# Storing the type codes of a group of edges as 8 rows instead of 1024 single elements

## What was changed

The codes of a group are now kept as one float column per tile, 128 partitions by 8. TensorE turns them into 8 partitions of 128 codes in the bank `ps_p`, ScalarE copies them to `code_rows` in bfloat16, and SyncE stores each half as 4 rows of 128 codes (256 bytes). The priority matmul, which uses the same bank, moves behind the masks of the destination nodes. Bytes and places in DRAM stay as they were.

```diff
-            code = two(sb, st, "b_code", [P, 2, TG], BF16)
+            code = two(sb, st, "b_code", [P, 2 * TG])
+            code_rows = two(sb, st, "b_code_rows", [2 * TG, P], BF16)
...
-                    def codes_of(b, par):
-                        return seq_rows[NTS:NTD + 1, bass.ds(b * BODY + par * GE, GE)].rearrange(
-                            "k (j p) -> p k j", p=P)
+                    def codes_of(b, par, k):
+                        return seq_rows[NTS + k:NTS + k + 1, bass.ds(b * BODY + par * GE, GE)].rearrange(
+                            "k (j p) -> (k j) p", p=P)
...
-                            take(sp, code_ok)
+                            take(sp, code_rows_ok)
                             for k in range(2):
-                                sp.dma_start(codes_of(b, par)[:, k], code[par][:, k], allow_slow_non_contiguous=True)\
+                                sp.dma_start(codes_of(b, par, k), code_rows[par][k * TG:(k + 1) * TG, :])\
                                     .then_inc(code_st[par], 16)
...
-                        if later(b):
-                            dve.wait_ge(code_st[par], 32 * b)
-                        V.tensor_copy(code[par][:], rows[par][:, :, :, D + 1]).then_inc(code_ok, 1)
+                        V.tensor_copy(code[par][:].rearrange("p (k j) -> p k j", k=2), rows[par][:, :, :, D + 1])\
+                            .then_inc(code_ok, 1)
...
                             A.activation(sT[0][:], ps_s[:], ACT.Copy).then_inc(s_copied, 1)
+                        if new:
+                            b, par = new
+                            if later(b):
+                                act.wait_ge(code_st[par], 32 * b)
+                            take(act, code_turned)
+                            A.activation(code_rows[par][:], ps_p[0:2 * TG, 0:P], ACT.Copy).then_inc(code_rows_ok, 1)
+                        if after:
                             take(act, d_turned2)
...
+                    def codes_turned(par):
+                        take(pe, code_ok)
+                        nc.tensor.transpose(ps_p[0:2 * TG, 0:P], code[par][:], ident[:]).then_inc(code_turned, 1)
...
                         if here:
                             take(pe, k_masked, 3)
+                        if new:
+                            codes_turned(new[1])
+                        if here:
                             by_type(ps_m, ra, kT, m_ok)
...
-                        if after:
-                            b, par = after
-                            pe.wait_ge(links_in[par], 32 * b + 32)
-                            nc.tensor.matmul(ps_p[:], pri[:], onehot[par][:], start=True, stop=True).then_inc(pri_ok, 1)
                         if here:
                             take(pe, prod_ok)
                             nc.tensor.matmul(ps_l[:], head_ones[:], prod[:], start=True, stop=True).then_inc(l_ok, 1)
                         if after:
+                            b, par = after
                             take(pe, d_masked, 2)
+                            pe.wait_ge(links_in[par], 32 * b + 32)
+                            nc.tensor.matmul(ps_p[:], pri[:], onehot[par][:], start=True, stop=True).then_inc(pri_ok, 1)
                             by_type(ps_q, wk, dT, q_ok)
```

More of the change, by code:

```diff
@@ L1505, in gnn_kernel @@
                 "got", "norm_st", "code_st", "types_in", "links_in", "x1_in", "x2_st")]
-            (staged, code_ok, var_ok, std_ok, affine, src_normed, dst_normed, s_turned, s_copied, s_masked, d_turned2,
+            (staged, code_ok, code_turned, code_rows_ok, var_ok, std_ok, affine, src_normed, dst_normed, s_turned, s_copied, s_masked, d_turned2,
              d_copied2, d_masked, types_free, q_ok, q_copied, k_ok, k_copied, k_masked, m_ok, prod_ok, l_ok, pri_ok,
@@ L1509, in gnn_kernel @@
              yvar_ok, ystd_ok, yaffine, x2_ok) = [sem(st, f"b_{n}") for n in (
-                "staged", "code_ok", "var_ok", "std_ok", "affine", "src_normed", "dst_normed", "s_turned", "s_copied",
+                "staged", "code_ok", "code_turned", "code_rows_ok", "var_ok", "std_ok", "affine", "src_normed", "dst_normed", "s_turned", "s_copied",
                 "s_masked", "d_turned", "d_copied", "d_masked", "types_free", "q_ok", "q_copied", "k_ok", "k_copied",
@@ L1837, in shares @@
                     def shares(par):
-                        take(pe, es_ok)
                         for j in range(TG):
@@ L1843, in shares @@
                         last.then_inc(es_rows_ok, 1)
-                        take(pe, inv_wide_ok)
-                        turn(ps_a, tiles(inv_wide[:])).then_inc(inv_ok, 1)
+                    def codes_turned(par):
+                        take(pe, code_ok)
+                        nc.tensor.transpose(ps_p[0:2 * TG, 0:P], code[par][:], ident[:]).then_inc(code_turned, 1)
                     def step(i, s):
@@ L1849, in step @@
                         if before:
+                            take(pe, es_ok)
                             shares(before[1])
+                            take(pe, inv_wide_ok)
+                            turn(ps_a, tiles(inv_wide[:])).then_inc(inv_ok, 1)
                         if here:
                             take(pe, k_masked, 3)
+                        if new:
+                            codes_turned(new[1])
+                        if here:
                             by_type(ps_m, ra, kT, m_ok)
```

## The computation

```python
def typed_linear(x, types, W):
    out = jnp.zeros((x.shape[0], W.shape[2]), x.dtype)
    for t in range(W.shape[0]):
        out = jnp.where((types == t)[:, None], x @ W[t], out)
    return out
...
kqv = typed_linear(x, ntype, W_kqv).reshape(n, H, D)
k_e, q_e, v_e = kqv[src], kqv[dst], kqv[src]
kw = edge_typed(k_e, etype, rel_att)
a = (kw * q_e).sum(-1) * rel_pri.T[etype] / jnp.sqrt(jnp.float32(D))
m = edge_typed(v_e, etype, rel_att)
# softmax of a over the edges of one dst, weighted sum of m, typed_linear with W_a, relu
```

## Baseline

| what | value |
|---|---|
| median of 3 runs | 5851.19 us |
| profiled execution | 5810.18 us |
| its span | 5808.4 us |
| busy over the span: PE, DVE, ACT, POOL | 2809.7, 3627.1, 2211.7, 3166.5 us |
| DMA packets in all, of these under 512 B | 996538, 247727 |
| gathers of the attention phase (line 1558) | 400, first and last start at 2913.0 and 4160.4 us |
| stores of the type codes (line 1584) | 100, first and last start at 2926.7 and 4205.6 us |

### Its profile

How to read it: one execution, slowest core, us unless ns; L and a number is a source line. 1 busy time by engine, 2 the same in 40 slices (tenths; PEclk the granted TensorE clock), 3 DMA queues, 4 the chain that set the end, 5 groups by cost and what they waited for, 6 DMA issues and landing times. The chain is left out here.

```text
span 5808.4 us, 69870 instructions
## 1 busy us (share of the span) xinstructions
PE 2809.7 (48%) x12743; PEld 1828.1 (31%) x12743; DVE 3627.1 (62%) x13358; ACT 2211.7 (38%) x4691; POOL 3166.5 (55%) x3076
## 2 busy tenths in 40 slices
PE   0000000376887775555447676777742267772111
PEld 0000000244554553333324344444422245551111
DVE  6767745466887885555446676666656667774333
ACT  0000000255665663333244454554445556662111
POOL 5667347555554546777733232333225557776776
PEclk9755555699999997777768788888765589995555
DMA  4564230122667886666589889999935555663332
GB/s 74 102 126 80 10 8 2 42 76 83 169 168 144 162 154 124 120 119 122 101 68 88 85 86 89 80 92 80 86 69 144 140 144 169 170 167 89 89 91 77
DMA packets 996538, 593.81 MB, mean 102 GB/s; under 512 B 247727, under 2 KB 916053, under 8 KB 996424
## 3 DMA queue, kind: packets, MB, share of 16 engines
q1 hardware_dynamic: 676778, 429.98, 37.5%
q0 software_dynamic: 118400, 109.99, 15.6%
q10 hardware_dynamic: 201296, 53.20, 5.9%
HBM read 416.97 MB, written 264.73 MB: 117 GB/s over the span
## 5 line engine op out<-in xcount | busy, mean ns | idle before, releaser
L1558 POOL DMA_INDIRECT b_rows<-node_ext,b_stage x400 | 405.3, 1013 | 854.3 <-POOLq L78 705.9
L1221 POOL DMA_INDIRECT h_rows<-e_rows,h_stage x400 | 407.0, 1018 | 247.9 <-POOLq L78 112.8
L344 PE MATMUL ps_dh<-dxT,w1s 128*128 128x512 f32 x784 | 451.7, 706 | 87.6 <-PEq L78 87.4
L353 PE MATMUL ps_do<-w2s,dh 128*128 128x128 f32 x3136 | 408.2, 284 | 0.0
L1237 POOL DMA_INDIRECT node_ext<-h_outr,h_stage_add x200 | 318.1, 1591 | 132.3 <-POOLq L78 79.8
L353 PEld LDWEIGHTS ps_do<-w2s,dh 128*128 128x128 f32 x3136 | 370.7, 194 | 48.0 <-issue 48.0
L1475 POOL DMA_INDIRECT m_xs<-x_rows,m_stage x200 | 199.1, 995 | 281.0 <-POOLq L78 237.5
L331 ACT ACTIVATE dh<-ps_dh,b1s 128x512 f32<-128x512 f32 x392 | 268.3, 686 | 201.1 <-ACTq L78 200.8
L320 ACT ACTIVATE dn<-dx,db,dr 128x128 f32<-128x128 f32 x784 | 322.4, 481 | 22.9 <-ACTq L78 22.3
L545 POOL DMA_INDIRECT rec_src<-rb_moved,rb_stage x200 | 198.4, 992 | 192.3 <-POOLq L78 134.6
L1221 POOL DMA_INDIRECT h_rows<-node_ext,h_stage x200 | 199.5, 997 | 158.8 <-POOLq L78 95.0
(11 more groups left out here) (398 smaller groups left out, 9149.9 us busy)
## 6 DMA issues: line engine op xcount, KB each, us to landing
dx<-in_x SPq DMA_DIRECT2D x196, 256.0 KB
out<-dy SPq DMA_DIRECT2D x196, 256.0 KB, 2.1
node_ext<-in_x ACTq DMA_DIRECT2D x50, 1000.0 KB, 8.4
e_rows<-h_outr SPq DMA_DIRECT2D x100, 256.0 KB
h_keep<-keep_src SPq DMA_DIRECT2D x150, 128.0 KB
h_e1r<-e_rows SPq DMA_DIRECT2D x50, 256.0 KB, 4.7
h_e2r<-e_rows SPq DMA_DIRECT2D x50, 256.0 KB, 5.9
src_x<-b_normal SPq DMA_DIRECT2D x50, 256.0 KB
```

Source lines behind the costliest of these rows:

```text
L344: nc.tensor.matmul(ps_dh[c][:], w1s[:, c * D:(c + 1) * D], dxT[s][:], start=True, stop=True)\
L353: last = nc.tensor.matmul(ps_do[:, j * P:(j + 1) * P], dh[s][:, c, j * P:(j + 1) * P], w2s[:, c, :], start=False, stop=(j == TG - 1 and c ...
L1221: gp.indirect_dma_start(rows[s][:, j, :], None, table, bass.IndirectOffsetOnAxis(ap=stage[s][:, j:j + 1], axis=0), bounds_check=bound, oob ...
L1558: gp.indirect_dma_start(rows[par][:, k, j, :], None, node_ext[0:N], bass.IndirectOffsetOnAxis(ap=stage[par][:, k, j:j + 1], axis=0), bound ...
```

## Timing with the edit

Run time went down by 4.4%.

The kernel after took 5579.6 us (median of 4 runs, 5579.06 to 5586.38), against 5835.66 us (4 runs, 5811.2 to 5873.04): a ratio of 0.9559 with a 95% interval of 0.9501 to 0.9616. The profiled executions differ by 5808.4 - 5584.7 = 223.7 us in span.

The account below looks back on a forecast made before the run. The prediction took the store of 1024 two-byte elements, waited for by SyncE, to fill the 26.2 us attention step. Gaining 5 us in 50 steps, 250 us, gave 5851 - 250 = 5601 us; predicted 5600 us, between 5500 and 5700 us.

Parts of the forecast that it names:

- 5 of the 6.7 us: Attention phase: logits started 6.7 us after their matmul ended; about 5 us of this should remain as gain per step.
- The wait of SyncE: Attention phase: SyncE's wait for the store of 1024 two-byte elements fills the step, 21.6 us in the step shown.
- DMA engines "busy all the time" and "free" afterwards: Attention phase: DMA engines busy at 0.93 and 1.01 of capacity; the change frees them for gathers and other loads.
- The added work: On the way to the masks: a small transposition and a small copy, 1 us of a step at most.
- the logits earlier by the 1.12 us: Attention phase: the priority matmul moves behind the logits' matmul, which should start earlier by its 1.12 us.
- the later start: Attention phase: the query matmuls start later because the priority matmul moves; no size given.
- the floor: Attention phase: TensorE's 18.8 us busy per step; reaching it, 7.4 us a step, would give 5480 us, not counted on.
- The strongest way to the other side: Logits' standstill has another cause and stays, added work costs 1 us in 50 steps: 5900 us; slower by over 1%: 0.02.

## Afterwards

### Why the prediction was right, and where its reason was not

**The time.** Forecast were 5600 us in a range of 5500 to 5700 us; the kernel took 5579.6 us (ratio 0.9559, 0.9501 to 0.9616). The store of the codes as single elements did set the length of a step, and the gain was sized at a place where the loss shows, the logits of the attention phase, which stood still behind their matmul. Part of the hit is luck: that 5 of the 6.7 us of one step remain was a choice, and that step was worse than most. From 3100 to 3900 us the waits before the logits (total us, times, longest us) were

```profile
DVE b_lg L1681 <- DVEq L78: 121.4, 25, 10.9
```

which is 4.0 us for each of the 30.5 steps of this stretch.

**The main cause.** Each group's 1024 type codes were written as two-byte elements side by side into two stretches of 1 KB of DRAM, and these writes held up the DMA traffic behind them: for 14 us of the 26.2 us step shown below it crawled. With such a store added to the changed kernel, which nothing reads and nothing but its own buffer waits for, the kernel took 5830.01 us, 1.0026 of the kernel before (0.9996 to 1.0056), against 5579.6 us without. With the same 1024 elements written 512 bytes apart it took 5583.76 us, and written to SBUF 5585.62 us, as without them. So it is not the number of packets and not their size alone, but small writes packed into the same short piece of memory. The change cures it by writing 8 runs of 256 bytes to the same places.

**The wait of SyncE, named as what fills the step: wrong.** The prediction took the 21.6 us between the store of the codes and the load of the types for one wait. In that step of the kernel before, SyncE first waited for normalized rows and issued two stores of them (start us, us, engine, line, operation):

```profile
3631.32 0.37 SPq L1587 DMA_DIRECT2D src_x<-b_normal  x1
3632.72 0.37 SPq L1589 DMA_DIRECT2D x_rows<-b_normal  x1
```

Only the rest, some 13.5 us until 3646.64 us, was for the codes, and that wait was a symptom. With the elements kept and the load of the types no longer waiting for them (it loaded other codes in place of the true ones) the kernel took 5871.99 us, no faster than before (1.0127, 1.0061 to 1.0192). With rows stored and SyncE made to wait 10 us in each step it took 5583.05 us.

**DMA engines "busy all the time" and "free" afterwards: the row was misread.** Their share in the kernel before was 0.93 to 1.01, and the prediction took it for engines at work. Busy time by stretch of the kernel before in one step, whose code stores are issued by 3625.1 us (start:end, length, PE, PEld, DVE, ACT, POOL, PEclk, DMA share, GB/s):

```profile
3626.00:3632.00 6.00, 4.69 (x14) 3.32 (x15) 4.69 (x9) 3.97 (x10) 0.00 (x0) 0.50 0.17 26
3632.00:3646.00 14.00, 13.67 (x54) 7.56 (x52) 5.54 (x26) 5.29 (x10) 7.97 (x8) 0.97 1.09 45
3646.00:3652.00 6.00, 0.00 (x0) 0.00 (x0) 5.31 (x19) 3.73 (x7) 0.00 (x0) 0.83 0.73 207
```

A mean near 1 is made of a stretch at 0.17, one at 1.09 that moves only 45 GB/s, and one at 207 GB/s. A share above 1 at a low rate is packets waiting. That no sum of work was full shows in half the elements too: with 512 of them a group beside the rows the kernel took 5796.32 us, 86% of the loss.

**How the hold-up reached VectorE and ScalarE.** In this step no load was late for the logits; the engines stood still with their inputs computed. Timeline of the kernel before in that step:

```profile
3637.60 0.63 DVE L1675 BATCH_NORM_AGGREGATE b_mv<-b_stt 128x2 f32<-128x6 f32 x8
...
3642.49 0.30 ACT L1802 ACTIVATE b_sd<-b_mv,eps_col 128x8 f32<-128x8 f32 x1 [6.95 <-issue]
```

The square root needs only the moments, which were done at 3638.23 us, and began 4.3 us later. For the logits the trace shows what was late: the semaphore update by which TensorE tells VectorE that their matmul is done. The matmul ended at 3639.65 us, the update stands at 3646.19 us, and the logits started 0.14 us later. From 3150 to 3850 us of the kernel before, 15 of the 26 updates of this kind that the trace has come more than 1 us after the end of their matmul, the latest 9.35 us; in the kernel after, and with the elements added 512 bytes apart, none of 32 comes more than 0.02 us after it. So signals between the engines were late in the kernel that stores the elements side by side, and not in the other two; why is not shown.

The Trainium skill, "Runtime: NRT & Kernel Launch", section "Instruction fetch mechanics", says that each engine's instructions come in blocks by a DMA queue of its own. Held-up blocks would be another way to late engines, but the trace speaks against it: the profile lists instruction packets as queues of their own (50 and 14 packets over the whole execution of the kernel before), and from 3200 to 4150 us, while the standstills go on, it has packets of two other queues only (queue, packets, MB, share):

```profile
q1 hardware_dynamic: 139561, 62.04, 76.9%
q0 software_dynamic: 9216, 19.48, 19.3%
```

**The size of the gain: near.** Forecast were 5 us of each of 50 steps; measured were 26.2 - 21.8 = 4.4 us a step, 220 us, with a span 223.7 us shorter. The added work was put at 1 us at most and measured 0.28 us for the transposition and 0.27 us for the copy. The prediction also expected the logits earlier by the 1.12 us of the priority matmul that moved behind theirs. They now start 0.16 us after their matmul, but what the move alone brings was not run: it was in the kernel that took 5830.01 us as well. ScalarE now waits 1.64 us for the queries, which fits the later start that the prediction named. TensorE, whose 18.8 us a step the prediction took as the floor, is now busy for (414.02 + 247.47) / 36.6 = 18.1 us of a step of 21.8 us, at a granted clock of 0.89 of 2.4 GHz where it was 0.82.

**The strongest way to the other side,** standstills of another origin that would stay, did not come: the wait before the logits fell from 10.9 us at most to 0.4 us, and came back to 15.5 us at most when the elements were added to the changed kernel.

The Trainium skill, "DMA: Bandwidth & Descriptors", section "Specifications", says that a transfer below 512 B is done as a read-modify-write. It names no place: by that alone the 1024 elements should cost the same wherever they lie in DRAM. The measurement differs, 5830.01 us side by side and 5583.76 us far apart, and it decides.

### What to carry to other kernels

A DMA share near 1 at a low rate is to be split into stretches of a few microseconds before it is called full: here the small packets were through in 2 us and those behind them crawled, and writing the same elements 512 bytes apart told that it was the place that they write to. When a few elements per partition have to go to DRAM side by side, turn them first, so that each run in DRAM comes from one partition; here that cost 0.28 us of TensorE and 0.27 us of ScalarE a step. Before a wait is made shorter, run the kernel once with the wait away and the transfer kept: here that would have shown that the wait was not what cost.

### What had not been expected of the hardware

The slow part is not the small store itself but what comes after it. With 1024 two-byte elements side by side, about 1050 small packets were through in 2 us, and then 27 GB/s were moved for 14 us; the queue of the gathers moved nothing from 3410 to 3424 us, though GpSimd was busy issuing them. With the elements 512 bytes apart the next 2 us moved 201 GB/s. Half as many elements cost 86% of the whole, which would fit writes that wait for each other on the same piece of DRAM, as many on each piece in both cases; that is not shown, and how large such a piece is was not measured. Nor was it expected that signals between engines come late, up to 9.35 us, while DMA traffic is held up.
